# Layer 2's product with W3 from f16 halves, and the first two units of layer 3 interleaved

**Profile.** One profiled execution on the slowest core, in us unless ns is written; L12 is line 12 of the kernel. 1 busy time (PEld: TensorE's weight loads), 2 busy tenths in 40 slices (PEclk: granted clock), 3 DMA queues, 4 the chain that ended last, 5 costly groups with the idle time before them and its releaser, 6 DMA issues.

```text
span 373.3 us, 5044 instructions
## 1 busy us (share of the span) xinstructions
PE 364.8 (98%) x1878; PEld 185.1 (50%) x1880; DVE 163.9 (44%) x362; ACT 155.3 (42%) x193; POOL 45.2 (12%) x100
## 2 busy tenths in 40 slices
PE   7999999999999999999999999999999999999995
PEld 7554545355455444434544444554555555555552
DVE  3688998698410143554360531254662320311112
ACT  2899899861422455544610000133225320411401
POOL 2435755210000000000003001011100000000000
PEclk9999999999999999999999999999999999999999
DMA  7996766514256545536000000000000010010101
GB/s 221 389 325 244 234 231 228 208 30 169 70 211 226 225 153 201 211 114 224 3 0 0 0 0 2 0 3 0 0 1 2 0 56 2 12 46 0 56 2 56
DMA packets 10323, 38.77 MB, mean 104 GB/s; under 512 B 960, under 2 KB 6080, under 8 KB 6336
## 3 DMA queue, kind: packets, MB, share of 16 engines
q1 hardware_dynamic: 10304, 38.51, 28.9%
HBM read 36.41 MB, written 2.10 MB: 103 GB/s over the span
## 4 chain that ended last, share of the span: by engine, by line
PE 73%; ACT 8%; DVE 7%; issue 4%; DMA 4%; POOL 3%; SPq 1%; DVEq 0%; ACTq 0%
PE acc L1078 17%; PE acc L1080 17%; PE acc L1079 17%; PE acc L1104 6%; DMA ring<-in_adj_t 4%; PE acc L1107 3%; ACT at_hi L374 3%; ACT at_lo L367 3%; DVE at_lo L620 2%; PE acc L1119 2%; PE acc L1026 1%; DVE colz L640 1%; PE work L1269 1%; POOL colz L315 1%; PE work L1127 1%
## 5 line engine op out<-in xcount | busy, mean ns | idle before, releaser
L1078 PE MATMUL acc<-at_lo,z_hi 128*128 128x512 f16 (+1 forms) x256 | 97.0, 379 | 0.0
L1079 PE MATMUL acc<-at_hi,z_lo 128*128 128x512 f16 (+1 forms) x256 | 97.0, 379 | 0.0
L1080 PE MATMUL acc<-at_hi,z_hi 128*128 128x512 f16 (+1 forms) x256 | 97.0, 379 | 0.0
L620 DVE SCALAR_TENSOR_TENSOR at_lo<-ring,ascale,at_hi 128x2048 f16<-128x2048 f32 x16 | 37.6, 2348 | 7.1 <-ACT at_hi L374 6.9
L1080 PEld LDWEIGHTS acc<-at_hi,z_hi 128*128 128x128 f16 x256 | 25.1, 98 | 30.2
L1078 PEld LDWEIGHTS acc<-at_lo,z_hi 128*128 128x128 f16 x256 | 25.2, 99 | 27.9 <-issue 0.4
L1079 PEld LDWEIGHTS acc<-at_hi,z_lo 128*128 128x128 f16 x256 | 25.1, 98 | 27.6
L374 ACT ACTIVATE at_hi<-ring,ascale 128x2048 f16<-128x2048 f32 x16 | 31.8, 1995 | 2.2 <-POOL ascale L319 2.2
L1104 PE MATMUL acc<-at_hi,z_hi 128*128 128x512 f16 x128 | 31.2, 380 | 0.0
L423 ACT ACTIVATE ring<-ring 128x2048 f32<-128x2048 f32 x16 | 30.4, 1901 | 0.0
L1026 PE MATMUL acc<-ring,z_lo 128*128 128x512 f32 x64 | 29.4, 597 | 0.8 <-DMA ring<-in_adj_t 0.7
(11 more groups left out here) (220 smaller groups left out, 425.8 us busy)
## 6 DMA issues: line engine op xcount, KB each, us to landing
ring<-in_adj SPq DMA_DIRECT2D x16, 1024.0 KB, 4.9
ring<-in_adj_t SPq DMA_DIRECT2D x15, 1024.0 KB, 4.8
xs<-in_x SPq DMA_DIRECT2D x3, 512.0 KB, 10.8
out<-xs SPq DMA_DIRECT2D x3, 512.0 KB, 3.0
ring<-in_adj_t SPq DMA_DIRECT2D x2, 512.0 KB, 6.2
xs<-in_x SPq DMA_DIRECT2D x2, 256.0 KB, 5.2
w7s<-in_L_gnn_W SPq DMA_DIRECT2D x1, 256.0 KB, 3.0
out<-xs SPq DMA_DIRECT2D x1, 256.0 KB, 2.2
```

Of the source, the lines that this page charges most:

```text
L620: nc.vector.scalar_tensor_tensor(out=at_lo[:, c, :], in0=ring[:, c % CG, :], scalar=ascale[:, c:c + 1], in1=at_hi[:, c, :], op0=ALU.mult, ...
L1078: nc.tensor.matmul(out_, zh, b, start=first, stop=False)
L1079: nc.tensor.matmul(out_, zl, a, start=False, stop=False)
L1080: return nc.tensor.matmul(out_, zh, a, start=False, stop=last)
```

**Timings so far.**

| what | value |
|---|---|
| median of 3 runs | 375.77 us (374.99 to 375.85) |
| the profiled execution's own time | 375.15 us, span 373.3 us |
| TensorE matmuls (PE) | 364.8 us busy, 98% of the span |
| VectorE (DVE) | 163.9 us, 44% |
| ScalarE (ACT) | 155.3 us, 42% |
| the chain that ended last, TensorE's share | 73% |
| the group of the product with a weight, 128x64 f32, 32 matmul records | 4.2 us, 274 ns each |
| mean granted clock of TensorE | 0.999 |

**Reference program.**

```
h = maximum(layernorm(x), 0)
z = relu(adj @ (h @ W1))      # layer 1, W1 256x128
z = relu(adj @ (z @ W2))      # layer 2, W2 128x128
z = relu(adj @ (z @ W3))      # layer 3, W3 128x64
z = relu(adj @ (z @ W4))      # layer 4, W4 64x128
z = relu(adj @ (z @ W5))      # layer 5, W5 128x128
z = relu(adj @ (z @ W6))      # layer 6, W6 128x256
x = x + z
h = maximum(layernorm(x), 0)
a = adj + I;  d = a.sum(1) ** -0.5
out = x + relu((d[:, None] * a * d[None, :]) @ h @ W)
```

**Change tried.** W3 is scaled by a power of two and split into two f16 halves. Layer 2's transposed result is scaled by a power of two found from z's maximum and split in the same way, by ScalarE and VectorE, and the product with W3 is three f16 matmuls instead of one in f32 for each 128 nodes. Its slot goes from step 2 to step 5 of the next unit; the last one goes from step 5 to step 9 of layer 3's first unit, ahead of which two steps of the second unit are put. The maxima of W6 and W and the halves of W4 and W5, which stood before the first evacuation of layer 2, stand behind its first and second group. In layer 4 the first product with W4 goes from step 15 among the high halves of the second unit to step 9 among its low halves.

```diff
@@ ScalarE
             def t_hi(l, it):
                 act.wait_ge(t_ready, it + (4 * (l - 1) + 1))
-                if l == 3 and it > 0:
-                    act.wait_ge(z_mm, it + 4 * 3 - 4)
+                if l < 4 and it > 0:
+                    act.wait_ge(z_mm, it + 4 * (l - 1))
...
-                src, scale = (zT[:, :], mm[:, 4:5]) if l == 3 else (pT, tmul4[:, 0:1])
+                src, scale = {2: (zT[:, :], tmul2[:, 0:1]), 3: (zT[:, :], mm[:, 4:5]), 4: (pT, tmul4[:, 0:1])}[l]
                 nc.scalar.activation(tH[:, 0, :], src, ACT.Copy, scale=scale).then_inc(t_high, 1)
...
             for it in range(G):
+                t_hi(2, it)
                 hi(2, it, Q)
@@ VectorE
+            def scale_of_t2():
+                step(nc.vector.tensor_scalar(tinv2[:, :], gmax[:, 2:3], K[:, 7:8], TINY * TO_HALF, ALU.mult, ALU.max))
+                step(nc.vector.tensor_scalar(tinv2[:, :].bitcast(I32), tinv2[:, :].bitcast(I32), EXPONENT, None,
+                                             ALU.bitwise_and))
+                nc.vector.tensor_tensor(w3back[:, :], w3back[:, :], tinv2[:, :], ALU.mult)
+                step(nc.vector.reciprocal(tmul2[:, :], tinv2[:, :]))
...
+                if l == 2:
+                    scale_of_t2()
...
+            def halved(w, k, room, halves, signal):
+                step(nc.vector.tensor_scalar(w, w, wrec[:, k:k + 1], room, ALU.mult, ALU.mult))
+                step(nc.vector.tensor_copy(halves[:, 0], w))
+                nc.vector.tensor_tensor(halves[:, 1], w, halves[:, 0], ALU.subtract).then_inc(signal, 1)
...
             for l in (2, 3, 4):
                 z_maximum(l, Q if l in (3, 4) else P)
+                if l == 2:
+                    weight_powers()
+                    halved(W3, 0, W3_ROOM, w3_halves, w3_split)
                 next_scale(l)
                 if l == 2:
-                    dve.wait_ge(w_late, 32)
-                    nc.vector.tensor_reduce(wmax[:, 0:1], w6s[:, :], AX.X, ALU.max, apply_absolute_value=True)
-                    nc.vector.tensor_reduce(wmax[:, 1:2], w7s[:, :, :], AX.XY, ALU.max,
-                                            apply_absolute_value=True).then_inc(wmax_done, 1)
-                    middle_weights()
-                if l == 2:
-                    with dve.Fori(0, G) as it:
+                    for it in range(G):
                         evacuate(2, it, relu=True)
+                        t_lo(2, it)
                         split(2, it)
+                        if it == 0:
+                            late_maxima()
+                        if it == 1:
+                            halved(W4, 1, W4_ROOM, w45_halves[:, 0], w45_split)
+                            halved(W5, 2, W5_ROOM, w45_halves[:, 1], w45_split)
@@ TensorE
                 elif l == 2:
-                    to_nodes(2, it, W3, Q)
+                    pe.wait_ge(w3_split, 1)
+                    pe.wait_ge(t_split, it + 1)
+                    for c in range(CG):
+                        out_ = acc[:, bass.ds(it * IT + c * Q, Q)]
+                        t_high_, t_low_ = tH[:, 0, c * P:(c + 1) * P], tH[:, 1, c * P:(c + 1) * P]
+                        nc.tensor.matmul(out_, t_low_, w3_halves[:, 0], start=True, stop=False)
+                        nc.tensor.matmul(out_, t_high_, w3_halves[:, 1], start=False, stop=False)
+                        last = nc.tensor.matmul(out_, t_high_, w3_halves[:, 0], start=False, stop=True)
+                    last.then_inc(z_mm, 1)
...
-                return {{3: 5, 4: 4, 6: 5 if l == 6 else 2}.get(of, 2): lambda: small_a(l, it)}
+                return {{2: 5 if l == 2 else 2, 6: 5 if l == 6 else 2}.get(of, 2): lambda: small_a(l, it)}
...
-            narrow_unit(3, 0, {5: lambda: small_a(2, G - 1)}, z_count=5, js=early)
+            pe.wait_ge(z_split, 6)
+            narrow_unit(3, 1, js=range(2))
+            narrow_unit(3, 0, {9: lambda: small_a(2, G - 1)}, z_count=5, js=early)
             narrow_unit(3, 0, z_count=5, js=late)
-            for it in range(1, G):
+            narrow_unit(3, 1, {15: lambda: small_a(3, 0)}, js=range(2, NC))
+            for it in range(2, G):
                 narrow_unit(3, it, {13: lambda: small_a(3, it - 1)})
...
-            narrow_unit(4, 1, {15: lambda: small_a(4, 0)}, js=range(4, NC))
+            narrow_unit(4, 1, lows={9: lambda: small_a(4, 0)}, js=range(4, NC))
```

More of the change, by code:

```diff
@@ L39 @@
 EPS = 1e-5
+W3_ROOM = 2.0 ** 10
 T4_ROOM = 2.0 ** -6
@@ L120, in adjacency_net @@
         gmul = sb("gmul", [P, 1], F32)
-        wpow = sb("wpow", [P, 2], F32)
-        wrec = sb("wrec", [P, 2], F32)
+        wpow = sb("wpow", [P, 3], F32)
+        wrec = sb("wrec", [P, 3], F32)
+        w3back = sb("w3back", [P, 1], F32)
+        tinv2 = sb("tinv2", [P, 1], F32)
+        tmul2 = sb("tmul2", [P, 1], F32)
         wboth = sb("wboth", [P, 1], F32)
@@ L155, in adjacency_net @@
         w45_halves = slot3[:, 6 * D + 4 * IT:6 * D + 4 * IT + 4 * P].rearrange("p (w s n) -> p w s n", w=2, s=2)
+        w3_halves = ring[:, 1, IT + CG * D:IT + CG * D + Q].bitcast(F16).rearrange("p (s n) -> p s n", s=2)
         tmp = ring[:, 1, IT:IT + CG * D].rearrange("p (c f) -> p c f", c=CG)
@@ L221, in adjacency_net @@
         mid_split = sem("mid_split")
+        w3_split = sem("w3_split")
         w45_split = sem("w45_split")
@@ L687, in take_scale @@
                     step(nc.vector.reciprocal(zmul[:, l:l + 1], zinv[:, l:l + 1]))
-                    if l == 5:
+                    if l == 3:
+                        nc.vector.tensor_scalar(mm[:, 3:4], zmul[:, 3:4], zinv[:, 2:3], w3back[:, 0:1], ALU.mult,
+                                                ALU.mult).then_inc(z_scale, 1)
+                    elif l == 5:
                         nc.vector.tensor_scalar(mm[:, 5:6], zmul[:, 5:6], zinv[:, 4:5], wboth[:, 0:1], ALU.mult,
@@ L797, in t_lo @@
             def t_lo(l, it):
-                dve.wait_ge(t_high, 4 * (l - 3) + it + 1)
-                src, scale = (zT[:, :], mm[:, 4:5]) if l == 3 else (pT, tmul4[:, 0:1])
+                dve.wait_ge(t_high, 4 * (l - 2) + it + 1)
+                src, scale = {2: (zT[:, :], tmul2[:, 0:1]), 3: (zT[:, :], mm[:, 4:5]), 4: (pT, tmul4[:, 0:1])}[l]
                 nc.vector.scalar_tensor_tensor(out=tH[:, 1, :], in0=src, scalar=scale, in1=tH[:, 0, :], op0=ALU.mult,
@@ L808, in mid_lo, with weight_powers, late_maxima @@
                                                op0=ALU.max, op1=ALU.subtract).then_inc(mid_split, 1)
-            def middle_weights():
-                step(nc.vector.tensor_scalar(wpow[:, :], cnorm[:, 4:6], TINY, None, ALU.max))
+            def halved(w, k, room, halves, signal):
+                step(nc.vector.tensor_scalar(w, w, wrec[:, k:k + 1], room, ALU.mult, ALU.mult))
+                step(nc.vector.tensor_copy(halves[:, 0], w))
+                nc.vector.tensor_tensor(halves[:, 1], w, halves[:, 0], ALU.subtract).then_inc(signal, 1)
+            def weight_powers():
+                step(nc.vector.tensor_scalar(wpow[:, :], cnorm[:, 3:6], TINY, None, ALU.max))
                 step(nc.vector.tensor_scalar(wpow[:, :].bitcast(I32), wpow[:, :].bitcast(I32), EXPONENT, None,
                                              ALU.bitwise_and))
-                nc.vector.tensor_scalar(wboth[:, :], wpow[:, 0:1], wpow[:, 1:2], 1.0 / (T4_ROOM * W4_ROOM * W5_ROOM),
+                nc.vector.tensor_scalar(w3back[:, :], wpow[:, 0:1], 1.0 / W3_ROOM, None, ALU.mult)
+                nc.vector.tensor_scalar(wboth[:, :], wpow[:, 1:2], wpow[:, 2:3], 1.0 / (T4_ROOM * W4_ROOM * W5_ROOM),
                                         ALU.mult, ALU.mult)
                 step(nc.vector.reciprocal(wrec[:, :], wpow[:, :]))
[L818 to L822, removed]
+            def late_maxima():
+                dve.wait_ge(w_late, 32)
+                nc.vector.tensor_reduce(wmax[:, 0:1], w6s[:, :], AX.X, ALU.max, apply_absolute_value=True)
+                nc.vector.tensor_reduce(wmax[:, 1:2], w7s[:, :, :], AX.XY, ALU.max,
+                                        apply_absolute_value=True).then_inc(wmax_done, 1)
             def degrees():
@@ L1095, in unit, with narrow_unit @@
                     done.then_inc(acc_done, 1)
-            def narrow_unit(l, it, slots={}, z_count=None, js=range(NC)):
+            def narrow_unit(l, it, slots={}, z_count=None, js=range(NC), lows={}):
                 out_, i = acc[:, it * IT:(it + 1) * IT], slice(it * IT, (it + 1) * IT)
@@ L1105, in narrow_unit @@
                 for j in js:
+                    if j in lows:
+                        lows[j]()
                     half = slice(j % 2 * Q, j % 2 * Q + Q)
@@ L1133, in small_a @@
                 elif l == 2:
-                    to_nodes(2, it, W3, Q)
+                    pe.wait_ge(w3_split, 1)
[7 more added lines that the diff above has]
+                    last.then_inc(z_mm, 1)
                 elif l == 3:
-                    pe.wait_ge(t_split, it + 1)
```

(3 more changed lines are left out.)

**Outcome.** The kernel now needs 0.9% less time.

The changed kernel took 372.13 us, median of 5 runs (371.69 to 372.86); the kernel before, run beside it, 375.53 us (374.86 to 375.85). The ratio is 0.991, 95% interval 0.9896 to 0.9925: faster by 2.8 to 3.9 us. The forecast was 373.6 us, 372.3 to 375.0, so the time lies just under the range: the direction was right, the gain was forecast too small.

The account below looks back on a forecast made before the run. TensorE was taken to set the pace through layers 2 to 4; 3.4 us saved on W3's product and two waits, less 1.3 us for the hand-over, gave net 2.1 us and 373.6 us, between 372.3 and 375.0.

Parts of the forecast that it names:

- product with W3, four groups: Layers 2 and 3: twelve f16 matmuls take 0.35 us for 0.95 in f32, saving 1.5 us for three groups, 0.6 for the last.
- gap ahead of the first such product: Layer 2: TensorE's 0.7 us wait goes, because maxima and W4, W5 halves leave the stretch before the first evacuation.
- first product with W4, its slot moved: Layer 4: TensorE's 0.6 us wait for the low halves of the transposed result goes because the slot moves back.
- price of the hand-over at the end of layer 2: Hand-over to ScalarE and back, 2.2 us, makes TensorE wait about 0.3 and 1.0 us: 1.3 us against the gain.
- a wait of 0.3 us ahead of the last product with W3: End of layer 2: slot comes after 11 matmuls, 2.4 us, halves ready some 2.6 us after; wait about 0.3 us.
- a wait of 1.0 us ahead of the first transposed result of layer 3: Layer 3: last part of z, the scale and this result come about 1.0 us later, slot hardly moved: 1.0 us new wait.
- The forecast's way to a slower kernel: Hand-over 1.3 us longer: loop slots wait 0.7 us each, both end waits grow by 1.3, giving 376.9 us; slower 0.06.

**Why the gain was larger than predicted.**

**The main cause.** TensorE sets the pace in layers 2 to 4, and the product of layer 2's transposed result with W3 costs it 0.35 us a group in f16 halves where it cost 0.84 to 0.95 us in f32. With that product alone put back to f32 the kernel took 374.51 us, 0.9973 of the kernel before, where the whole change has 0.991; from the start of layer 2 to that of layer 5 it took 95.00 us, the changed kernel 92.68 and the kernel before 95.65. So 2.3 us of a gain of 3.0 us in these layers go when the product is put back: 1.96 are the four products' own time (0.49 us each), and 0.36 are a longer wait behind the last one, which goes with an idle time of VectorE whose cause was not tried.

The four terms, forecast and as the traces have them, in us of TensorE's time:

| term | forecast | measured |
|---|---|---|
| product with W3, four groups | -2.1 | -2.19 (0.94 + 0.84 + 0.84 + 0.95 to 0.34 + 0.35 + 0.34 + 0.35) |
| gap ahead of the first such product | -0.7 | -0.82 (gone) |
| first product with W4, its slot moved | -0.6 | -0.32 (0.76 gone, 0.43 back) |
| price of the hand-over at the end of layer 2 | +1.3 | +0.33 |
| sum | -2.1 | -3.0 |

The hand-over is the way of layer 2's transposed result over ScalarE and VectorE, which make its f16 halves before TensorE can multiply them. The first three terms come to 3.33 us where 3.4 was forecast; that this sum is so near is partly luck, since W4's slot gave 0.3 us less and the other two 0.2 more.

**Right: the product.** The forecast took eight matmuls of an identity product, 0.23 us, as the measure for the twelve of the new one and got 0.35; the trace has 0.35. That the loop groups would save 0.5 and the last one 0.6 held too, with one exception: the first group saved 0.6. The 0.1 us by which the first and the last group saved more is no time of the product: there the transposed result came just as TensorE wanted it, and the first weight load could not start ahead of the first matmul (both at 97.30 for the first group, both at 130.79 for the last). Where the result came earlier, with the maxima and the halves of W4 and W5 moved alone, the load started 0.13 us ahead and the f32 product took 0.84 us.

**Right: the first wait.** The forecast was that 0.7 us ahead of the first product with W3 would go. Moving the maxima and the halves of W4 and W5 alone (with VectorE's loop unrolled in the same edit) made layer 2 0.93 us shorter: the gap of 0.82 us, and the 0.1 us of the first product.

**Half wrong: the slot of W4's product.** The forecast was that the 0.6 us ahead of the first product with W4 would go with its slot moved back. Its wait went, but moving this slot alone shortened layer 4 by 0.32 us: of the 0.76 us that went, 0.43 came back, in two halves.

- The product of full width now stands among matmuls of 64 output rows, and each change between the two forms costs TensorE about 0.1 us: the start of a low-half matmul lies 0.31 us behind that of the full-width one ahead of it, where full-width ones lie 0.216 us apart, and on the way back about 0.12 us is added. Two more changes cost 0.21 us. The Trainium skill says on its page "TensorEngine Tiling (Array Packing)", section "Key Properties", that changing the tiling mode drains TensorE; the trace agrees in that each change costs time, 0.09 us one way and 0.12 the other.
- The low halves run two at a time, an even and an odd step, 0.216 us a pair: two take 0.34 us, four 0.55, twelve 1.41, sixteen 1.85, but five take 0.76 and seven 0.98, as long as six and eight would by that count. Step 9 stands between the two of a pair, so seven pair times are paid where six were: 0.22 us. By these numbers an even step would have kept them; that was not run.

**The step that failed: the price of the hand-over.** It was put at 1.3 us at the end of layer 2 and was 0.33. The forecast was a wait of 0.3 us ahead of the last product with W3 and, because the last part of z would come 1.0 us later, a wait of 1.0 us ahead of the first transposed result of layer 3, "whose slot has hardly moved". The last part of z did come later: 3.87 us after the start of layer 3, where it had been 2.96. But three things were left out of the sum.

- The two steps of the second unit put ahead of that slot are 0.86 us of work that has to be done anyway. I counted only their two high-half matmuls, and them only for the first wait. They cover the first wait wholly, and TensorE reaches the second slot 9.65 us after the start of layer 3, not 9.39: later than before, although the product is 0.6 us shorter. Without the two steps the first wait is there, as a gap of 0.64 us, and layer 3 takes 0.40 us longer.
- The two waits lie on one chain and do not add up. A wait at the first slot makes TensorE late at the second by as much: without the two steps TensorE reaches the second slot 9.41 us after the start of layer 3, and loses only 0.13 us there.
- Two small slacks. In the kernel before, the low halves were ready about 0.2 us before TensorE wanted them; and VectorE's idle time ahead of the scale's next step was 0.50 us in the changed kernel where it had been 0.86 in the kernel before. So the first evacuation of layer 3 came 7.42 us after the start of layer 3 and not 6.87: 0.55 later, not 1.0. Take away 0.26 for TensorE's later arrival and 0.2 for the slack, and 0.1 is left; the trace has 0.12.

What did cost something is the piece itself: cutting two steps off a unit adds two changes of form, about 0.21 us, which with the 0.12 us makes the 0.33 of the table.

The forecast's way to a slower kernel, a hand-over 1.3 us longer beside the row sums on ScalarE, did not come: the four hand-overs took 2.23 to 2.29 us. Its sum was also wrong: three waits of 0.7 us and two of 1.3 are 4.7 us on top of 373.6, which gives 378.3 us and not 376.9.

The idle time ahead of the scale, on VectorE, in the kernel before and in the changed one:

```profile
135.74 0.21 DVE L700 TENSOR_SCALAR bnd<-gmax,K 128x1 f32<-128x1 f32 x1 [0.86 <-POOL gmax L333]
```

```profile
134.56 0.21 DVE L718 TENSOR_SCALAR bnd<-gmax,K 128x1 f32<-128x1 f32 x1 [0.50 <-POOL gmax L339]
```

GpSimd's reduction takes 0.37 us in both; the idle time was 0.86 us also with the f32 product put back and with W4's slot alone moved, and 0.50 with the maxima alone moved and without the two steps ahead. Why it is one or the other was not tried.

**What stays open.** The traces account for 3.0 us between the start of layer 2 and that of layer 5, and nothing behind it. The medians differ by 3.4, with an interval of 2.8 to 3.9; what is over 3.0 lies within that interval, and the stretch ahead of layer 2 differs by up to 1.5 us between single profiles. 375.77 less 3.0 is 372.8 us, which the range would have held: the mis-sized price put the time near its lower end, and that spread, by chance as far as these runs show, put it just below.

**What to carry to other kernels.**

Where TensorE never stops, price a change by start-to-start distances on TensorE, and walk every slot behind it again: work put ahead of a slot covers a wait there, and a wait paid at one slot is not paid again at the next on the same chain. A small f32 product that loads a new operand into the array for each call, as the one here, can be worth splitting into f16 halves even at three matmuls for one, if the halves can be made on engines with room and the slot is moved back by the hand-over. Don't count a removed wait in full when the work that fills it changes the form of the matmuls or cuts a pair that runs side by side: look at what the pieces cost by themselves.

**What the runs showed of the hardware.**

A small f32 product costs about the same whether it has 64 or 128 columns: four calls with W2 (128 columns) take 0.89 us (81.09 to 81.98), four with W3 (64 columns) 0.84. In f16 the time goes with the columns, from start to start: 0.029 us a matmul with 64 columns (L1173 to L1175), 0.056 with 128 (L1209 to L1211, the product with W5). So one f32 call with 64 columns takes as long as seven f16 ones, 0.21 us, and three f16 matmuls take 0.09. The weight-load records of the f32 product are 192 ns long and those of the f16 one 98 ns; the Trainium skill, page "TensorE: Matmul & The Clock Gate", section "Weight-path perf modes — Fast Weight Load (FWL) and DoubleRow", says that the fast load of weights is on for 128 weights of a type other than FP32, and these two numbers agree with it. That the loads are what holds the f32 product was not tried by itself.

```profile
81.09 1.05 PE L1153 MATMUL acc<-wts,zT 128*128 128x128 f32 x8
81.98 0.59 PE L1058 MATMUL acc<-ring,z_lo 128*128 128x512 f32 x1
...
L1173 PEld LDWEIGHTS acc<-ring x16: 98/98/98, 98.9 to 131.0; 128*128 128x128 f16 x16
...
L1153 PEld LDWEIGHTS acc<-wts,zT x32: 186/192/192, 76.4 to 86.6; 128*128 128x128 f32 x32
```

The first two of these rows are the changed kernel's timeline of TensorE at the end of layer 1, the other two its weight loads by line (shortest, median and longest in ns).
